# Scoring the chunks of two heads in one visit of TensorE, half of them in the ring's odd slot

## The chip, the cores and the metric

The kernel runs on one core of one Trainium2 chip. Its engines are TensorE (PE in the profile, its weight loads are PEld), VectorE (DVE), ScalarE (ACT), GpSimd (POOL) and SyncE (SP, which issues the DMAs). The metric is the device time of one execution in microseconds (us). Three runs of the kernel before gave a median of 1066.91 us (1066.91 to 1068.81).

## The reference

Sixteen sequences of 512 tokens with 128 features go through one layer. The input is normalised; an attention branch and a mixture-of-experts branch read it, and both are added to the input:

```python
xn = _layernorm(x)
# attention: 16 heads of 8; query block 0 (64 rows) sees all 512 keys,
# block i sees the key blocks i-1, i, i+1
p = softmax(q_block @ k_window.T / sqrt(8)); out = p @ v_window; out @ Wo + bo
# experts: 8 heads of 16, 16 experts, top 2 by softmax of t @ expert_emb
hmid = gelu(t @ W1 + b1); eo = hmid @ W2 + b2      # all experts, then the top 2 weighted and summed
return x + attention + experts
```

Before the softmax the kernel needs the maximum of each query row. It gets it from an extra pass of the scores, the *chunk scores*, whose only use is that maximum.

## The kernel before, in words

`over_batches` runs 16 sequences. Each has a gelu phase (`gelu_phase`) and a softmax phase (`softmax_phase`). A gelu phase works on the experts of one sequence and, beside them, on the chunk scores of the same sequence, on the end of the attention of the sequence before (`with_out`), and on the normalisation and projections of the sequence after (`early`). Of the 16 gelu phases the first has no `with_out` and the last no `early`; 14 have all of it. Each engine runs its own program in the order in which it is written out; semaphores tie them together. There is no scheduler.

PSUM has eight banks. `ring` holds four, two slots of two banks; `chunks` two (`s_bank`, `c_bank`); `u_bank` and `g_bank` one each. `Uses` counts, for each of these places, which use follows which: a use is claimed by waiting on the place's `free` semaphore, and read by waiting on its `full` semaphore.

A gelu phase has 16 steps i (`PAIRS`). In the rest of this text:

- H(n), `hidden` (line 940), n = 2i and 2i + 1: eight matmuls of 99 rows by 32 columns into ring slot n % 2. ACT then takes the whole slot through the gelu (line 567). H(n) waits for the gelu of n - 2 through `hid_ready`.
- C(i), `score_chunks` (line 920): the chunk scores of step i, in tiles of 64 by 64; twelve matmuls for an even i, eight for an odd one, into `chunks`. DVE reduces them to maxima (`take_max`, line 699), 1024 columns for an even i, 768 for an odd one, and frees `chunks` for the next step. Steps 2g and 2g + 1 belong to the same pair of heads g.
- `beside(i)`: for some steps another piece of PE work: the transposes of the attention output (`turn_o` at steps 1 and 3, `turn_back` at 5), the values (4), the output projection (6), the transpose of the normalised rows (7), the projections t, q, k (8, 9, 10), a transpose of maxima (11), the logits (13). `attend` runs at steps 0, 1 and 2. DVE or ACT reads each result. Steps 12, 14 and 15 have none.
- S(i - 3), `second` (line 953), from step 3 on: four fp32 matmuls of 128 rows by 32 columns from what the gelu left, into `u_bank` (even number) or `g_bank` (odd). DVE reads it in `gate_half` (line 731).

Around the change the order is:

```python
# PE, a step:   H(2i), C(i), beside(i), attend, S(i-3), H(2i+1)
# DVE, a step:  take_max(i), [join_max], what belongs to beside(i), gate_half(i-3)
```

PE's program for a step with no `beside` is thus H C S H. After the phase PE computes the scores again in the softmax phase, with the maxima subtracted, and ACT takes their exponential.

Of the kernel before, what the change touches and what calls it, by code (L numbers as in the profile page):

```python
# [8 lines left out]
ALU = mybir.AluOpType  # L9
# [8 lines left out]
BZ = 64  # L18
# [10 lines left out]
HALF = 64  # L29
# [50 lines left out]
LAG = 3  # L80

LEAD = 3
ATTEND_AT = {0: (0, 1, 2, 3), 1: (4, 5), 2: (6, 7)}
# [4 lines left out]

S, C, U, G = range(4)
PLACE = {"o0": U, "o1": G, "values": U, "back": G, "out": U, "xn": G, "t": U, "q": G, "k": U, "max0": G,
         "logits": G, "max1": S, "att0": U, "att1": G, "comb": C, "gates0": S, "gates1": C}

# [1 line left out]
def place(use):  # L96

    if use in PLACE:
        return PLACE[use]
    kind, n = use  # L100
    return {"ch": (S, S), "sec": (U, G)}[kind][n % 2]


def uses_of_gelu(with_out, early):

    beside = {VALUES: "values", MAX0: "max0"}
    if with_out:
        beside.update({TURN_O0: "o0", TURN_O1: "o1", TURN_BACK: "back", OUT: "out"})
    if early:
        beside.update({TURN_XN: "xn", PROJ_T: "t", PROJ_Q: "q", PROJ_K: "k", LOGITS: "logits"})  # L110
    order = ["att1"] if with_out else []
    for i in range(PAIRS):
        order.append(("ch", i))
        if i in beside:
            order.append(beside[i])
        if i >= LAG:
            order.append(("sec", i - LAG))
    return order
# [25 lines left out]
class Uses:  # L144


    def __init__(self):
        self.count, self.order = [Count() for _ in range(4)], [[] for _ in range(4)]

    def phase(self, order):  # L150
        for k in range(4):
            self.count[k].up(len(self.order[k]))
            self.order[k] = [use for use in order if place(use) == k]

# [21 lines left out]
def program(nc, x, first, weights, rows, biases, w1b1, minus_d, zeros_d, ones_d, out):  # L176
    with ExitStack() as ctx:
# [6 lines left out]
        def sem(name):  # L184
            return ctx.enter_context(nc.semaphore(name))
# [68 lines left out]
        ring = ps("ring", [P, 2, 2, N])  # L254
# [24 lines left out]
        g_full, g_free = sem("g_full"), sem("g_free")  # L279
        s_full, s_free = sem("s_full"), sem("s_free")  # L280
        c_full, c_free = sem("c_full"), sem("c_free")
        banks = (s_bank, c_bank, u_bank, g_bank)
        full, free = (s_full, c_full, u_full, g_full), (s_free, c_free, u_free, g_free)
        hid_ready, prob_ready = sem("hid_ready"), sem("prob_ready")
        halves_added = sem("halves_added")
        residual_ready, y_out = sem("residual_ready"), sem("y_out")
# [308 lines left out]
        def _(dve):  # L595
            step, x_s, r_s, pz_s, m_s, m_in_s, res_s, gates_s, mx_s = (Count() for _ in range(9))
            uses = Uses()
# [95 lines left out]

            def take_max(i):
                g = i // 2
                dve.wait_ge(s_full, uses.full(("ch", i)))
                n, to = ((8, 0), (6, 16))[i % 2]
                src = chunks[:, :, 0:n * BZ].rearrange("p a (n w) -> p a n w", w=BZ)
                nc.vector.tensor_reduce(  # L699
                    part_max[:, g % 4, to:to + 2 * n].rearrange("p (a n) -> p a n", a=2), src, AX.X,  # L700
                    ALU.max).then_inc(s_free, 1)

            def join_max(h):
                dve.wait_ge(s_free, uses.full(("ch", 8 * h + 7)))
                out = [mx[h][x][:, :].rearrange("p (g i) -> p g i", g=4) for x in range(2)]
                nc.vector.tensor_reduce(out[0][:, :, 0], part_max[:, :, 0:8], AX.X, ALU.max)
                for x, i, at, n, w in ((0, 3, 16, 2, 3), (1, 1, 8, 2, 3), (1, 5, 22, 2, 3), (1, 7, 14, 1, 2)):
                    src = part_max[:, :, at:at + n * w].rearrange("p g (n w) -> p g n w", n=n)
                    ins = nc.vector.tensor_reduce(out[x][:, :, i:i + n], src, AX.X, ALU.max)
                ins.then_inc(mx_ready, 1)  # L710
                dve.wait_ge(mx_ready, mx_s.up())
# [66 lines left out]
            def gelu_phase(with_out, early):  # L778
                gates_s.up(32)
                uses.phase(uses_of_gelu(with_out, early))  # L780
                for i in range(PAIRS):
                    take_max(i)
                    if i % 8 == 7:
                        join_max(i // 8)
                    if with_out and i == TURN_O0:
                        normalise_o(0)
                    if with_out and i == TURN_O1:
                        normalise_o(1)
                    if i == VALUES:
                        take_v()  # L790
                    if with_out and i == TURN_BACK:
                        take_oT()
                    if with_out and i == OUT:
                        finish()
                    if early and i == PROJ_T:
                        take_t()
                    if i == MAX0:
                        take_mT(0)
                    if early and i == LOGITS:
                        take_logits()  # L800
                    if with_out and i == max(ATTEND_AT):
                        take_o(1)
                    if early and i == STATS:
                        norm_stats()
                    if early and i == NORM:
                        normalise()
                    if i >= LAG:
                        gate_half(i - LAG)

            def prologue():  # L810
# [42 lines left out]
        def _(pe):  # L853
# [54 lines left out]
            def score_chunks(i, p):  # L908

                g = i // 2  # L910
                claim(("ch", i))
                if i == 0:
                    wait(pe, c_free, uses.count[C].now)
                for pieces in CHUNK_PIECES[i % 2]:
                    for crossed, (qb, k0, width, col) in enumerate(pieces):
                        lo = key_range(qb)[0] + k0
                        for ab in range(2):
                            rows = slice(HALF * ab, HALF * (ab + 1))
                            half = ab ^ crossed
                            ins = mm((s_bank, c_bank)[crossed][HALF * half:HALF * (half + 1), col:col + width],  # L920
                                     q_st[p][rows, g, qb * BZ:(qb + 1) * BZ], k_st[p][rows, g, lo:lo + width],
                                     start=True, stop=True)
                ins.then_inc(s_full, 1)

            def turn_max(h):
                at = place(f"max{h}")
# [57 lines left out]
            def attend(grp, ms):  # L984

                at = place(f"att{grp}")
                if 0 in ms:
                    claim(f"att{grp}")
                for m in ms:
                    for lo, width in query_runs(m):  # L990
                        n = next(k for k in range(2) if m in [a for a, _ in UNITS[k]])
                        col = dict(UNITS[n])[m] + n * UNIT_WIDTH[0]
                        off = 0 if lo == 0 else BZ
                        for q in range(4):
                            ins = mm(banks[at][32 * q:32 * (q + 1), lo:lo + width], v_dg[:, V_ORDER.index(m), 4 * grp + q, :],  # L995
                                     prob_half[grp][:, q, col + off:col + off + width],
                                     start=(m == 0), stop=(m == NBK - 1), skip_group_check=True)
                if NBK - 1 in ms:
                    ins.then_inc(full[at], 1)
# [106 lines left out]
            def next_hidden(gi, p, with_out):  # L1106
                if gi > 1:
                    pe.wait_ge(hid_ready, hid_s.at(gi - 1))
                elif with_out:
                    pe.wait_ge(prob_ready, prob_s.at(gi - 1))  # L1110
                hidden(gi, p)

            def gelu_phase(p, with_out, early, lead=0):

                uses.phase(uses_of_gelu(with_out, early))
                if lead == 0:
                    pe.wait_ge(t_in, t_in_s.up(16 * NTERM))
                for i in range(PAIRS):
                    if 2 * i >= lead:
                        next_hidden(2 * i, p, with_out)  # L1120
                    if with_out and i == 0:
                        attend(1, ATTEND_AT[i])
                    if i == 0:
                        pe.wait_ge(clear_in, clear_s.up(16 * 2))
                        pe.wait_ge(q_in, q_in_s.up(16 * NTERM))
                        pe.wait_ge(k_in, k_in_s.up(16 * NTERM))
                    score_chunks(i, p)
                    beside(i, with_out, early)
                    if with_out and i > 0 and i in ATTEND_AT:
                        attend(1, ATTEND_AT[i])  # L1130
                    if i >= LAG:
                        second(i - LAG)
                    if 2 * i + 1 >= lead:
                        next_hidden(2 * i + 1, p, with_out)

            def prologue():
# [90 lines left out]
```

## Time and profile before

| | us |
|---|---|
| median of three runs | 1066.91 |
| profiled execution, its own time | 1066.35 |
| its span in the trace | 1064.2 |
| PE busy | 993.2 (93%) |
| DVE busy | 862.2 (81%) |
| ACT busy | 796.9 (75%) |
| POOL busy | 430.6 (40%) |

The profiled execution is 0.56 us below the median, and its span 2.15 us below its own time. The phase read here is the one of a sequence in the middle, whose first H starts at 543.30 us of the span, and whose last gelu ends at 590.32. A line such as `584.45 0.86 PE ring L940 x16` in the chain of waits says that from 584.45 us on, for 0.86 us, the path that sets the end ran through 16 matmuls of line 940, that is two groups H. A sequence of them without a gap means that PE did nothing but follow its own program there. In a timeline a merged row gives the first start and the time to the last end, and in brackets the idle time ahead of it with what ended it. PE's busy time counts the modelled end of each matmul, which overlaps the next.

### The profile page before, as it was taken

To read this page: it belongs to the slowest core of one execution; us is meant where nothing else is said; L and a number is where in the kernel's file an instruction comes from. 1 tells how busy PE (TensorE), PEld (TensorE's weight loads), DVE (VectorE), ACT (ScalarE), POOL (GpSimd) and SP (SyncE) were. 2 spreads that over 40 slices of the span, in tenths; PEclk is the share of its full clock that TensorE was granted. 3 is DMA by queue.
4 is the path that set the end of the run, shared out by engine and by line. 5 is a ranking of instruction groups with operands and counts; after the bars stand their busy time and mean duration, and the time that the engine had idled before them with its cause. 6 is when DMAs were issued, how large, how long until landed. Compare 5 with 4: busy or idle time off the path is not lost.

```text
span 1064.2 us, 44326 instructions
## 1 busy us (share of the span) xinstructions
PE 993.2 (93%) x19776; PEld 485.6 (46%) x19776; DVE 862.2 (81%) x1540; ACT 796.9 (75%) x882; POOL 430.6 (40%) x405
## 2 busy tenths in 40 slices
PE   2799999999999999999999999999999999999997
PEld 1345444454444545445454444545445454444534
DVE  8788788887888788788887888888788887888781
ACT  2488686877868678696877968778696877968784
POOL 5172451715326172441715326172351715326121
PEclk8699999999999999999999999999999999999999
DMA  4955658464684745658465684745657565674720
GB/s 101 166 103 121 128 103 161 70 144 97 116 167 78 148 92 120 136 103 160 71 132 109 111 172 70 154 96 119 134 103 141 90 134 107 111 164 71 152 55 22
DMA packets 114195, 123.21 MB, mean 116 GB/s; under 512 B 19059, under 2 KB 80883, under 8 KB 113892
## 3 DMA queue, kind: packets, MB, share of 16 engines
q1 hardware_dynamic: 114006, 120.38, 57.5%
q8 instruction: 156, 2.56, 1.0%
q14 instruction: 33, 0.27, 0.1%
HBM read 10.29 MB, written 4.19 MB: 14 GB/s over the span
## 4 chain that ended last, share of the span: by engine, by line
PE 63%; DVE 18%; ACT 14%; issue 3%; POOL 1%; DMA 0%; SPq 0%; ACTq 0%; DVEq 0%; POOLq 0%
PE ring L940 14%; ACT arena L552 10%; PE u_bank L953 7%; DVE part_max L699 6%; PE chunks L920 6%; PE g_bank L953 6%; PE u_bank L995 5%; DVE gated L731 4%; PE ring L979 4%; PE g_bank L995 4%; PE u_bank L876 3%; PE u_bank L1030 3%; DVE v_dg L689 2%; ACT L552 2%; PE chunks L965 2%
## 5 line engine op out<-in xcount | busy, mean ns | idle before, releaser
L567 ACT ACTIVATE arena<-ring 128x1024 f32<-128x1024 f32 x512 | 498.3, 1022 | 231.2 <-PE ring L940 231.2
L473 POOL TENSOR_TENSOR gated<-gated 128x512 f32<-128x512 f32 x128 | 174.9, 1366 | 429.0 <-DVE gated L731 426.7
L699 DVE TENSOR_REDUCE part_max<-chunks 128x16 f32<-128x1024 f32 (+1 forms) x256 | 278.6, 1088 | 63.1 <-PE chunks L920 62.3
L940 PE MATMUL ring<-t_st,w_st 99*32 99x512 bf16 x4096 | 278.1, 383 | 10.7 <-DMA t_st<-t_parts 10.5
L552 ACT ACTIVATE arena<-ring 128x1024 f32<-128x1024 f32 (+1 forms) x256 | 217.5, 929 | 4.3 <-PE ring L979 0.5
L940 PEld LDWEIGHTS ring<-t_st,w_st 99*32 99x32 bf16 x4096 | 115.0, 96 | 197.7 <-issue 104.5
L953 PE MATMUL g_bank<-arena,weights 128*32 128x512 f32 (+1 forms) x1152 | 138.7, 553 | 0.0
L953 PE MATMUL u_bank<-arena,weights 128*32 128x512 f32 x1024 | 137.0, 601 | 0.0
L979 PE MATMUL ring<-q_st,k_st 64*64 64x64 bf16 (+2 forms) x4096 | 106.7, 217 | 19.3 <-ACT arena L552 16.2
L731 DVE SCALAR_TENSOR_TENSOR gated<-g_bank,first,gated 128x512 f32<-128x512 f32 x128 | 95.8, 748 | 27.4 <-PE g_bank L953 24.9
L731 DVE SCALAR_TENSOR_TENSOR gated<-u_bank,first,gated 128x512 f32<-128x512 f32 x128 | 95.8, 749 | 26.3 <-PE u_bank L953 24.2
L979 PEld LDWEIGHTS ring<-q_st,k_st 64*64 64x64 bf16 x4096 | 69.4, 106 | 104.2 <-ACT arena L552 71.7
L920 PE MATMUL chunks<-k_st,q_st 64*64 64x192 bf16 (+1 forms) x2560 | 99.9, 249 | 8.6 <-DVE part_max L699 6.6
L920 PEld LDWEIGHTS chunks<-k_st,q_st 64*64 64x64 bf16 x2560 | 47.9, 106 | 117.3 <-issue 88.8
L482 POOL TENSOR_TENSOR y<-y,bo 128x128 f32<-128x128 f32 x64 | 27.3, 458 | 96.3 <-DMA y<-in_x 96.3
L995 PE MATMUL u_bank<-arena,v_dg 128*32 128x64 f32 (+3 forms) x1664 | 65.4, 285 | 0.0
L995 PE MATMUL g_bank<-arena,v_dg 128*32 128x64 f32 (+3 forms) x1664 | 57.9, 282 | 0.1
L680 DVE COPY gates<-chunks 128x512 f32<-128x512 f32 x32 | 20.7, 686 | 33.7 <-PE chunks L895 33.7
L995 PEld LDWEIGHTS g_bank<-arena,v_dg 128*32 128x32 f32 x1664 | 37.4, 110 | 14.4 <-issue 2.5
L438 POOL TENSOR_TENSOR rstd<-var_eps,minus_half 128x4 f32<-128x4 f32 x16 | 16.3, 1019 | 67.8 <-DVE var_eps L619 67.8
L965 PE MATMUL chunks<-gated,weights 128*32 128x256 f32 x512 | 40.9, 391 | 0.0
L953 PEld LDWEIGHTS u_bank<-arena,weights 128*32 128x32 f32 x1024 | 26.1, 109 | 29.3 <-issue 26.4
(115 smaller groups left out, 1139.0 us busy)
## 6 DMA issues: line engine op xcount, KB each, us to landing
gated<-gates SPq DMA_DIRECT2D x256, 256.0 KB, 5.4
t_st<-t_parts SPq DMA_DIRECT2D x96, 128.0 KB, 4.5
q_st<-q_parts SPq DMA_DIRECT2D x96, 128.0 KB
k_st<-k_parts SPq DMA_DIRECT2D x96, 128.0 KB, 2.9
xt<-in_x SPq DMA_DIRECT2D x16, 256.0 KB, 5.0
y<-in_x SPq DMA_DIRECT2D x16, 256.0 KB, 3.9
out<-y SPq DMA_DIRECT2D x16, 256.0 KB, 5.6
q_st<-m_parts SPq DMA_DIRECT2D x192, 4.0 KB, 1.8
```

Source lines behind the costliest of these rows:

```text
L473: nc.gpsimd.tensor_tensor(gated[:, 2 * j, :], gated[:, 2 * j, :], gated[:, 2 * j + 1, :], ALU.add).then_inc(halves_added, 1)
L552: nc.scalar.activation(prob_half[g // 4][:, g % 4, at:at + UNIT_WIDTH[n]], src, ACT.Exp).then_inc(prob_ready, 1)
L567: nc.scalar.activation(hid[:, gi % G_RING, :, :], ring[:, gi % 2, :, :], ACT.Gelu).then_inc(hid_ready, 1)
L699: nc.vector.tensor_reduce(part_max[:, g % 4, to:to + 2 * n].rearrange("p (a n) -> p a n", a=2), src, AX.X, ALU.max).then_inc(s_free, 1)
L731: nc.vector.scalar_tensor_tensor(gated[:, n, :], banks[at][:, :], b2col[:, n % 2:n % 2 + 1], gated[:, n, :], ALU.add, ALU.mult).then_inc(f ...
L876: ins = mm(banks[at][cols, :], weight[:, cols], xnT[:, :], start=True, stop=True)
L920: ins = mm((s_bank, c_bank)[crossed][HALF * half:HALF * (half + 1), col:col + width], q_st[p][rows, g, qb * BZ:(qb + 1) * BZ], k_st[p][row ...
L940: ins = mm(ring[32 * q:32 * (q + 1), gi % 2, a, :], w1_st[:, t * P + 32 * q:t * P + 32 * (q + 1)], t_st[p][:, h, :], start=True, stop=True)
L953: ins = mm(banks[at][32 * a:32 * (a + 1), tok], w2_sb[:, t, :], hid[:, slot, a % 2, tok], start=True, stop=True)
L965: ins = mm(c_bank[32 * q:32 * (q + 1), tok], head_sum[:, group, :], gated[:, 8 * group + 2 * q, tok], start=(group == 0 and tok.start == 0 ...
L979: ins = mm(ring[HALF * half:HALF * (half + 1), n, bank, c0:c0 + width], k_st[p][rows, g, m * BZ:(m + 1) * BZ], q_st[p][rows, g, lo:lo + wi ...
L995: ins = mm(banks[at][32 * q:32 * (q + 1), lo:lo + width], v_dg[:, V_ORDER.index(m), 4 * grp + q, :], prob_half[grp][:, q, col + off:col + ...
```

## The change

Odd chunk scores go into ring slot 1 instead of `chunks`. They get a place of their own, R, with semaphores `r_full` and `r_free`. At an even step i PE computes C(i + 1), into ring slot 1, and right behind it C(i), into `chunks`. Odd steps have no chunk scores. Ring slot 1 is thus written by H(2i - 1), by C(i + 1) and by H(2i + 1) in turn. So C(i + 1) waits for the gelu of H(2i - 1), and H(2i + 1) waits for `r_free`, which DVE's `take_max(i + 1)` gives.

S(i - 3) stands at the head of an even step, ahead of H(2i); at an odd step it stays between the two groups. At step 0 `attend` is cut in two, half ahead of the chunk scores and half behind them. On DVE an even step begins with `gate_half(i - 3)`, then `take_max(i + 1)`, then `take_max(i)`; `join_max` moves from steps 7 and 15 to 6 and 14.

```diff
-    return {"ch": (S, S), "sec": (U, G)}[kind][n % 2]
+    return {"ch": (S, R), "sec": (U, G)}[kind][n % 2]
...
-        order.append(("ch", i))
+        if i % 2 == 0:
+            order += [("ch", i + 1), ("ch", i)]
...
-                src = chunks[:, :, 0:n * BZ].rearrange("p a (n w) -> p a n w", w=BZ)
+                src = (chunks, ring[:, 1, :, :])[i % 2][:, :, 0:n * BZ].rearrange("p a (n w) -> p a n w", w=BZ)
...
-                    take_max(i)
-                    if i % 8 == 7:
+                    if i % 2 == 0:
+                        if i >= LAG:
+                            gate_half(i - LAG)
+                        take_max(i + 1)
+                        take_max(i)
+                    if i % 8 == 6:
                         join_max(i // 8)
...
-                    if i >= LAG:
+                    if i >= LAG and i % 2 == 1:
                         gate_half(i - LAG)
...
-                            ins = mm((s_bank, c_bank)[crossed][HALF * half:HALF * (half + 1), col:col + width],
+                            bank = (ring[:, 1, crossed, :] if i % 2 else chunks[:, crossed, :])
+                            ins = mm(bank[HALF * half:HALF * (half + 1), col:col + width],
...
                 for i in range(PAIRS):
+                    even = i % 2 == 0
+                    if i >= LAG and even:
+                        second(i - LAG)
                     if 2 * i >= lead:
                         next_hidden(2 * i, p, with_out)
-                    if with_out and i == 0:
-                        attend(1, ATTEND_AT[i])
                     if i == 0:
+                        if with_out:
+                            attend(1, ATTEND_AT[0][:2])
+                            pe.wait_ge(prob_ready, prob_s.now)
...
-                    score_chunks(i, p)
+                    if even:
+                        if i > 0 or lead > 1:
+                            pe.wait_ge(hid_ready, hid_s.at(max(2 * i, 2 if lead > 1 else 0)))
+                        score_chunks(i + 1, p)
+                        score_chunks(i, p)
+                    if with_out and i == 0:
+                        attend(1, ATTEND_AT[0][2:])
                     beside(i, with_out, early)
                     if with_out and i > 0 and i in ATTEND_AT:
                         attend(1, ATTEND_AT[i])
-                    if i >= LAG:
+                    if i >= LAG and not even:
                         second(i - LAG)
                     if 2 * i + 1 >= lead:
+                        if even:
+                            pe.wait_ge(r_free, uses.full(("ch", i + 1)))
+                        elif i == 1:
+                            pe.wait_ge(r_free, uses.full(("ch", 1)))
                         next_hidden(2 * i + 1, p, with_out)
```

On PE, from S(9) in step 12 to C(15), before (L920 is the chunk scores, L953 S, L940 H, two groups in a row of 16, L885 the logits):

```order
L953 MATMUL g_bank<-arena,weights 32x512 x4
L940 MATMUL ring<-t_st,w_st 32x512 x16
L920 MATMUL chunks<-k_st,q_st 64x192 x8
L885 MATMUL g_bank<-first,t 32x128 x16
L953 MATMUL u_bank<-arena,weights 32x512 x4
L940 MATMUL ring<-t_st,w_st 32x512 x16
L920 MATMUL chunks<-k_st,q_st 64x192 x8
L920 MATMUL chunks<-k_st,q_st 64x128 x4
L953 MATMUL g_bank<-arena,weights 32x512 x4
L940 MATMUL ring<-t_st,w_st 32x512 x16
L920 MATMUL chunks<-k_st,q_st 64x192 x8
```

And from S(9) in step 12 to C(15) now (lines 8 further down: L928 chunk scores, L961 S, L948 H, L892 the logits):

```order
L961 MATMUL g_bank<-arena,weights 32x512 x4
L948 MATMUL ring<-t_st,w_st 32x512 x8
L928 MATMUL ring<-k_st,q_st 64x192 x8
L928 MATMUL chunks<-k_st,q_st 64x192 x8
L928 MATMUL chunks<-k_st,q_st 64x128 x4
L948 MATMUL ring<-t_st,w_st 32x512 x16
L892 MATMUL g_bank<-first,t 32x128 x16
L961 MATMUL u_bank<-arena,weights 32x512 x4
L948 MATMUL ring<-t_st,w_st 32x512 x8
L961 MATMUL g_bank<-arena,weights 32x512 x4
L948 MATMUL ring<-t_st,w_st 32x512 x8
L928 MATMUL ring<-k_st,q_st 64x192 x8
```

Where two visits of chunk scores stood apart there is one, and at step 12 nothing stands between it and the H that writes ring slot 1 again.

On DVE, steps 2 to 5, before (L737 copies the attention output, L624 normalises, L745 and L746 normalise the attention output of `turn_o`, L689 takes the values):

```order
L699 TENSOR_REDUCE part_max<-chunks 128x16
L737 COPY o_sb<-g_bank 128x512
L624 TENSOR_SCALAR xn<-xt,mean_var,rstd 128x128 x4
L699 TENSOR_REDUCE part_max<-chunks 128x12
L745 RECIPROCAL rden<-g_bank 128x32
L746 TENSOR_TENSOR o_tok<-g_bank,rden 128x4x64
L731 SCALAR_TENSOR_TENSOR gated<-u_bank,first,gated 128x512
L699 TENSOR_REDUCE part_max<-chunks 128x16
L689 TENSOR_TENSOR v_dg<-u_bank,rows 64x40x8
```

And now (L701 the maxima, L740 the copy, L626 normalising, L748 and L749 the attention output, L734 the gates, L691 the values):

```order
L701 TENSOR_REDUCE part_max<-ring 128x12
L701 TENSOR_REDUCE part_max<-chunks 128x16
L740 COPY o_sb<-g_bank 128x512
L626 TENSOR_SCALAR xn<-xt,mean_var,rstd 128x128 x4
L748 RECIPROCAL rden<-g_bank 128x32
L749 TENSOR_TENSOR o_tok<-g_bank,rden 128x4x64
L734 SCALAR_TENSOR_TENSOR gated<-u_bank,first,gated 128x512
L734 SCALAR_TENSOR_TENSOR gated<-g_bank,first,gated 128x512
L701 TENSOR_REDUCE part_max<-ring 128x12
L701 TENSOR_REDUCE part_max<-chunks 128x16
L691 TENSOR_TENSOR v_dg<-u_bank,rows 64x40x8
```

Two reductions stand ahead of the copy of the attention output and ahead of the values, where one stood.

## Rows read from the trace of the kernel before

**Rows 1.** The page's first part: busy time of each engine over the span.

```profile
PE 993.2 (93%) x19776; PEld 485.6 (46%) x19776; DVE 862.2 (81%) x1540; ACT 796.9 (75%) x882; POOL 430.6 (40%) x405
```

**Rows 2.** Busy time by stretch: from:to, length, engines, then PE's granted clock.

```profile
36.00:44.00 8.00, 6.41 (x76) 2.17 (x80) 6.18 (x18) 3.72 (x4) 1.02 (x1) 0.50 0.84 152
543.30:567.70 24.40, 23.44 (x468) 12.54 (x472) 20.75 (x46) 15.38 (x17) 3.57 (x3) 1.00 0.82 150
567.70:590.30 22.60, 22.28 (x361) 9.23 (x352) 18.66 (x30) 17.67 (x19) 17.94 (x16) 1.00 0.46 84
```

**Rows 3.** Chain of waits, second half of the phase: start, length, what.

```profile
567.27 0.87 PE ring L940 x16
...
577.27 0.32 PE chunks L920 x8
...
582.51 1.08 PE g_bank L885 x32
583.60 0.86 PE u_bank L953 x8
584.45 0.86 PE ring L940 x16
585.32 0.35 PE chunks L920 x12
585.66 0.99 PE g_bank L953 x8
...
587.53 0.29 PE chunks L920 x8
...
589.30 1.02 ACT arena L567
```

**Rows 4.** Chain of waits, first half of the phase.

```profile
543.30 0.55 PE ring L940 x8
543.84 1.41 PE g_bank L995 x40
...
547.29 0.59 PE u_bank L1010 x4
547.88 1.01 PE g_bank L995 x32
...
561.79 1.88 PE u_bank L1030 x64
```

**Rows 5.** Timeline: start, length, engine, line, operation, idle time ahead.

```profile
546.93 0.36 PE L920 MATMUL chunks<-k_st,q_st 64*64 64x192 bf16 x8 [0.35 <-DVE part_max L699]
...
551.30 0.68 DVE L737 COPY o_sb<-g_bank 128x512 f32<-128x512 f32 x1
...
555.30 1.15 PE L904 MATMUL u_bank<-weights,xnT 128*64 128x64 f32 x32 [0.25 <-DVE gated L731]
...
556.50 1.53 DVE L689 TENSOR_TENSOR v_dg<-u_bank,rows 64x320 f32<-64x320 f32 x4
...
578.74 1.11 PE L940 MATMUL ring<-t_st,w_st 99*32 99x512 bf16 x16
...
585.72 1.22 DVE L699 TENSOR_REDUCE part_max<-chunks 128x16 f32<-128x1024 f32 x1
...
586.86 0.74 DVE L731 SCALAR_TENSOR_TENSOR gated<-g_bank,first,gated 128x512 f32<-128x512 f32 x1
...
587.13 1.94 ACT L567 ACTIVATE arena<-ring 128x1024 f32<-128x1024 f32 x2 [0.27 <-PE ring L940]
...
587.88 0.96 DVE L699 TENSOR_REDUCE part_max<-chunks 128x12 f32<-128x768 f32 x1 [0.28 <-PE chunks L920]
```

**Rows 6.** Chain of waits, the last gelu phase: its first H, H(15), its last gelu.

```profile
990.67 0.55 PE ring L940 x8
...
1013.79 0.93 PE ring L940 x16
...
1032.32 1.02 ACT arena L567
```

More of the change, by code:

```diff
@@ L87 @@
 MAX0, LOGITS = 11, 13
-S, C, U, G = range(4)
+S, C, U, G, R = range(5)
 PLACE = {"o0": U, "o1": G, "values": U, "back": G, "out": U, "xn": G, "t": U, "q": G, "k": U, "max0": G,
@@ L147, in __init__ @@
     def __init__(self):
-        self.count, self.order = [Count() for _ in range(4)], [[] for _ in range(4)]
+        self.count, self.order = [Count() for _ in range(5)], [[] for _ in range(5)]
     def phase(self, order):
-        for k in range(4):
+        for k in range(5):
             self.count[k].up(len(self.order[k]))
@@ L281, in program @@
         c_full, c_free = sem("c_full"), sem("c_free")
+        r_full, r_free = sem("r_full"), sem("r_free")
         banks = (s_bank, c_bank, u_bank, g_bank)
-        full, free = (s_full, c_full, u_full, g_full), (s_free, c_free, u_free, g_free)
+        full, free = (s_full, c_full, u_full, g_full, r_full), (s_free, c_free, u_free, g_free, r_free)
         hid_ready, prob_ready = sem("hid_ready"), sem("prob_ready")
@@ L695, in take_max @@
                 g = i // 2
-                dve.wait_ge(s_full, uses.full(("ch", i)))
+                dve.wait_ge((s_full, r_full)[i % 2], uses.full(("ch", i)))
                 n, to = ((8, 0), (6, 16))[i % 2]
-                src = chunks[:, :, 0:n * BZ].rearrange("p a (n w) -> p a n w", w=BZ)
+                src = (chunks, ring[:, 1, :, :])[i % 2][:, :, 0:n * BZ].rearrange("p a (n w) -> p a n w", w=BZ)
                 nc.vector.tensor_reduce(
                     part_max[:, g % 4, to:to + 2 * n].rearrange("p (a n) -> p a n", a=2), src, AX.X,
-                    ALU.max).then_inc(s_free, 1)
+                    ALU.max).then_inc((s_free, r_free)[i % 2], 1)
             def join_max(h):
-                dve.wait_ge(s_free, uses.full(("ch", 8 * h + 7)))
+                dve.wait_ge(r_free, uses.full(("ch", 8 * h + 7)))
+                dve.wait_ge(s_free, uses.full(("ch", 8 * h + 6)))
                 out = [mx[h][x][:, :].rearrange("p (g i) -> p g i", g=4) for x in range(2)]
@@ L919, in score_chunks @@
                             half = ab ^ crossed
-                            ins = mm((s_bank, c_bank)[crossed][HALF * half:HALF * (half + 1), col:col + width],
+                            bank = (ring[:, 1, crossed, :] if i % 2 else chunks[:, crossed, :])
+                            ins = mm(bank[HALF * half:HALF * (half + 1), col:col + width],
                                      q_st[p][rows, g, qb * BZ:(qb + 1) * BZ], k_st[p][rows, g, lo:lo + width],
                                      start=True, stop=True)
-                ins.then_inc(s_full, 1)
+                ins.then_inc((s_full, r_full)[i % 2], 1)
             def turn_max(h):
```

## The prediction

> **What bounds the kernel now.** I read the page's busy times first: PE 93%, DVE 81%, ACT 75% [rows 1]; PE is the candidate, but with DVE so close a new wait of PE on DVE can be dear. Then the busy time by stretch: a middle gelu phase runs from 543.30 to 590.32, 47.02 us, and in it the busy records leave PE 0.96 us of 24.40 and 0.32 of 22.60, at a granted clock of 1.00 [rows 2]. Then the chain of waits, which tells what PE's time goes into. In the second half it is PE's own program, piece behind piece [rows 3]. Two groups H take 0.86, so 0.43 each. S takes 0.86 behind 32-column fp32 work and 0.99 behind a chunk visit: a change of tile shape costs 0.13. An even chunk visit takes 0.35, an odd one 0.29, each with its entry of 0.13. In the first half PE also waits for DVE: 0.35 us ahead of C(1), for the maxima of C(0), and 0.25 ahead of the values, for a gate [rows 5]. So the phase is PE's program plus a little over 1 us of waits, and the change is priced as a shorter program with other waits.
>
> **What is removed.** An odd chunk visit no longer stands by itself; its eight matmuls run in front of the even visit's twelve in the same tile shape. The visit of a pair is 0.29 + 0.35 - 0.13 = 0.51. At steps 9, 11, 13 and 15 two shape changes go (0.26 each); at 1, 3, 5 and 7 a 128x128 transpose follows anyway, so one goes (0.13). Together 4 x 0.26 + 4 x 0.13 = 1.56 us a phase. Today's waits on DVE go too, and the new order brings its own.
>
> One price here rests on no row: S straight behind H, which before never occurs. The nearest row is `attend`, also fp32 with 32 columns, straight behind an H: 1.41 for 832 columns [rows 4], and at the 0.86 for 512 columns of S [rows 3] these are 1.40, so there is no 0.13 in it; I take 0.86. The other end is 0.99, some nine times a phase, 1.2 us a phase. The Trainium skill, "TensorEngine Tiling (Array Packing)", Key Properties, says that a change of tiling mode drains TensorE, not a change of tile. By it H and S, both of 32 columns on all row groups, would share a mode and S would cost 0.86; charged as a change of mode it would be 0.99.
>
> **What is added.** Three waits of PE, each at the head of its queue, so that all later PE work stands behind it.
>
> *H(2i + 1) on `r_free`.* DVE starts the odd maxima 0.06 after the visit's last matmul (587.53 + 0.29, then 587.88), needs 0.96 [rows 3, 5], and PE restarts about 0.04 later: 1.05 after C(i + 1). Of that C(i) hides 0.22, which leaves 0.84 to what `beside(i)` offers: at step 0 half an `attend` (1.00), at 2 a quarter (0.94), the values 1.15, the output projection 1.88, t and k 0.99 each, as S behind a visit, which streams as many columns [rows 3 to 5]. All cover it. Steps 12 and 14 have nothing: 0.84 each in full.
>
> *C(i + 1) on the gelu of H(2i - 1).* A gelu takes 1.02, or 0.92 behind another (two in 1.94) [rows 3, 5]. From step 4 on S and H, 1.29, stand between and hide it. Step 2 has no S, only H. Counted from the phase's start, H(3) ends at 5.49 (0.55 + 0.54 + 0.51 + 1.00 + 0.43 + 0.43 + 0.59 + 1.01 + 0.43), its gelu at 6.55, H(4) at 5.93: with the semaphore C(3) starts at 6.60, a wait of 0.67.
>
> *Claims behind a later DVE.* DVE's records overlap by about 0.08 (585.72 + 1.22 against 586.86) [rows 5]. At step 3 the transpose needs `g_bank`, which the copy of `attend` (0.68) frees behind both maxima of the late step 2: these start at 6.95 and 7.81, the copy ends at 9.63, the transpose starts at 9.68; PE was ready at 6.60 + 0.51 + 0.94 + 0.86 = 8.91: 0.77. At step 5, S(2) needs `u_bank`, freed by the values' 1.53 [rows 5] behind gate(1) and two maxima. H(7) ends at 9.68 + 0.59 + 0.99 + 0.43 = 11.69, S(1) and H(8) at 12.98, so the maxima start at 13.33 and 14.19, the values at 15.33 and end at 16.86; PE is ready at 12.98 + 0.51 + 1.15 + 0.53 + 0.43 + 0.59 = 16.19: 0.70 with the semaphore. Smaller ones, found in the same way: 0.12 at step 8 (ACT's copy of the transposed rows), 0.04 at 10, 0.22 at 14 (DVE's two passes over the logits).
>
> **Laid out by stretch**, before from the starts of H [rows 3, 4, 5] plus 0.43:
>
> - H(0) to the end of H(15): before 567.70 - 543.30 = 24.40. Now sixteen H 7.10 (the first 0.55, the one behind the values 0.53), five S 4.69 (three behind transposes), four visits 2.04, `attend` 3.49 (in proportion to 1.41 and 1.01), four transposes 2.36 (0.59 each), values 1.15, output 1.88: 22.71. With 0.67 + 0.77 + 0.70 of waits 24.85: +0.45.
> - to the end of H(23): before 578.74 + 0.43 - 567.70 = 11.47. Now S, H, visit, t, two H, q, S, H: 5.80 and 0.12; the same with k and the transposed maxima in place of t and q: 5.16 and 0.04. The maxima take 0.22: behind C(11) (577.59) they and S took 1.15 up to 578.74. 11.12 in all: -0.35.
> - to the end of H(27): before 584.88 - 579.17 = 5.71. Now S, H, visit, three H, logits 0.97 (1.08 less most of a change of shape), S: 4.92, and the bare 0.84: 5.76, +0.05.
> - to the end of the last gelu: before 590.32 - 584.88 = 5.44. Now two S, four H, visit: 3.95, with 0.22 and 0.84: 5.01. ACT, which sat idle in the bare step and has the last gelus packed behind one another, ends 1.18 later instead of 1.05: 6.19, +0.75.
>
> That is +0.90 a phase. A group that starts out of a wait took 0.07 longer (0.36 at 546.93 against 0.29) [rows 3, 5]; seven such starts are 0 to 0.5, I take half: **+1.15 a phase**, times 14 phases with all their work, **16.1**.
>
> The last phase has no t, k, transposed rows or logits: steps 8 and 10 are bare too. Before, its H(15) ends 23.55 after its start and its last gelu 19.12 later [rows 6]. Now 24.65 (the same sum without the transposed rows, and with S(4) 0.5 behind the output's reader on DVE), and four pairs of 0.86 + 0.43 + 0.51 + 0.84 + 0.86 + 0.86 + 0.43 = 4.79, the transposed maxima 0.22, the tail 1.18: 20.56. With restarts **+3**. The first phase has bare steps 0, 2 and 6, but runs its start at half clock [rows 2] and loses its wait on C(0)'s maxima; bounds 0 and 4, I take **+2**. The softmax phases start from the last gelu and keep their order: 0. Loads of the next sequence wait on POOL's splits, whose inputs come no later than POOL is free; 0, bound +0.5 a phase.
>
> Sum: 16.1 + 3 + 2 = 21.1 on the profiled execution's 1066.35 = 1087.5; the median is 0.56 above that execution: **1088 us**. Its own range: with the three waits of the first half halved, 1072; with S at 0.99 behind H, 1106.
>
> **Rivals.**
>
> *Faster: the first half does not pay.* PE's waits at steps 2, 3 and 5 (2.14 a phase, with restarts 2.3) would be absent if DVE got through its pairs of maxima while PE works. For it: DVE is busy 20.75 of 24.40 there [rows 2], so it has 3.6 of slack, and PE no longer meets DVE at odd steps. Against: the three claims are for results that stand behind both maxima in DVE's written order. Then a phase is 1.15 - 2.3 = -1.15, 15 of them -17: 1050. It decides if the transpose of step 3 starts within 0.1 of the H ahead of it. 0.13.
>
> *No change: waits and savings balance.* If a change of shape is dearer than 0.13 by 0.1, twelve of them pay the 1.15: 1067. For it: 0.13 is read from one kind of neighbour. Against: the same 0.13 on entry explains 0.29 and 0.35. 0.07.
>
> *Dearer: every even step shows its reduction.* If DVE falls behind by one gate (0.74) at steps 0 to 10, the cover is gone there: up to 0.84 x 6 = 5.0 a phase, over 15 phases 76: 1164; half of it 1125. For it: at DVE 81% there is little room. Against: the covers above are longer than 0.84, and DVE enters steps 8 and 10 free. 0.08. The Trainium skill, "Perfetto Trace Analysis", Matmuls, asks that independent matmul groups rotate through PSUM banks so that the evacuation of one overlaps the matmuls of the next. Slot 1 breaks that rule here at each even step, and by the rule this rival would be the forecast; the rows say that work on other banks fills six of the eight gaps.
>
> **Chances.** Forecast 0.72, faster 0.13, no change 0.07, dearer 0.08. Within 0.2%, 2.1 us, the two kernels cannot be told apart. So slower by more than that 0.80, same 0.07, faster 0.13. The range 1066 to 1106 leaves out the faster case and the worse part of the dearer one, and holds the bounds of S behind H, of the restarts and of the odd phases.
>
> **What would show it.** In a middle phase: one visit of 20 chunk matmuls per pair in about 0.51; S at 0.86 behind H; PE idle by 0.84 ahead of H(25) and H(29), ended by the maxima of `ring`; idle by about 0.7 ahead of C(3) (ACT), ahead of the transpose of step 3 and ahead of S(2) (DVE); the phase 48.2 long instead of 47.02; ACT's wait for the ring larger. It is wrong if PE finds DVE done at steps 3 and 5, if H behind a bare visit starts sooner than 1.0 after C(i + 1), or if the softmax phases change their length.

## The result and the profile after

The changed kernel takes 1110.24 us (median of four, 1109.72 to 1110.97) where the kernel before takes 1066.96: the ratio is 1.0401, with a 95% interval of 1.0387 to 1.0414. It is slower by 43 us. The forecast had the side, the places of the long waits and nearly their idle time, and half the size: 21 us.

The page's first part, to be laid beside [rows 1]:

```profile
PE 981.8 (89%) x19776; PEld 484.5 (44%) x19776; DVE 860.3 (78%) x1540; ACT 805.0 (73%) x882; POOL 430.7 (39%) x405
```

PE is busy 11.4 us less than before and the span is 44.7 us longer (1108.9): what is added is idle time of PE. Busy time by stretch of a middle gelu phase, first half and second half, in the columns of [rows 2]:

```profile
565.42:590.70 25.28, 23.05 (x465) 12.31 (x464) 20.70 (x46) 15.59 (x17) 5.24 (x7) 1.00 0.79 150
590.70:614.94 24.24, 21.92 (x361) 9.20 (x360) 19.07 (x32) 18.01 (x19) 18.25 (x16) 1.00 0.47 88
```

The phase is 49.52 us long instead of 47.02, and PE is idle in 4.55 of it instead of 1.28. The granted clock is 1.00 in both halves, as before. The next phase's first H starts at 631.82, so the softmax phase takes 16.88; before it takes 607.20 - 590.32 = 16.88 too. The chain of waits through the second half, whose counterpart is [rows 3]:

```profile
590.73 1.06 PE g_bank L961 x8
591.79 0.43 PE ring L948 x8
592.23 0.29 PE ring L928 x8
592.52 0.22 PE chunks L928 x12
592.74 0.99 PE u_bank L883 x8
593.73 0.90 PE ring L948 x16
594.63 0.86 PE g_bank L883 x8
595.49 0.95 PE u_bank L961 x8
...
604.14 0.90 DVE part_max L701
605.05 0.04 issue
605.09 1.05 PE ring L948 x16
...
608.57 1.11 PE g_bank L961 x8
609.67 0.03 issue
609.70 0.75 DVE gated L734
610.45 0.92 DVE part_max L701
611.38 0.04 issue
611.42 0.65 PE ring L948 x8
```

Up to step 9 it is PE's program as forecast: the merged visit takes 0.29 + 0.22, and t, two H and q follow without a hole. In the steps without cover the chain leaves PE and goes through DVE. The groups that stand behind such a hole count longer in the chain: two H 1.05 where they took 0.86, one H 0.65 where it took 0.45, S 1.11 where it takes 0.86. The idle time itself is in the timeline, in the brackets:

```profile
605.09 1.05 PE L948 MATMUL ring<-t_st,w_st 99*32 99x512 bf16 x16 [0.85 <-DVE part_max L701]
...
611.42 1.05 PE L948 MATMUL ring<-t_st,w_st 99*32 99x512 bf16 x16 [0.84 <-DVE part_max L701]
```

A bracket counts from the modelled end of the group ahead. Where nothing waits, the next group starts before that end. Two places in the kernel before, H behind a chunk visit and H behind S:

```profile
545.19 0.41 PE L920 MATMUL chunks<-k_st,q_st 64*64 64x192 bf16 x12
545.53 1.05 PE L940 MATMUL ring<-t_st,w_st 99*32 99x512 bf16 x16
...
587.75 1.06 PE L953 MATMUL u_bank<-arena,weights 128*32 128x512 f32 x8
588.64 0.62 PE L940 MATMUL ring<-t_st,w_st 99*32 99x512 bf16 x8
```

Behind S, which also has tiles of 32 columns, H starts 0.17 before the end (588.81). Behind the visit, where the tile shape changes, it starts only 0.07 before it (545.60). A wait takes away this overlap too. So it costs its bracket and 0.17 to 0.18 more between groups of 32 columns, or its bracket and 0.07 more where the shape changes anyway.

### The profile page after: what moved, and what is told of

Read it like the earlier page. It is cut to its first block, busy times and chain, and to the rows that moved or that the text cites. A ratio compares the mean times of both kernels' runs of the same rounds, so it can differ in the third digit from the quotient of the medians.

```text
span 1108.9 us, 44629 instructions
## 1 busy us (share of the span) xinstructions
PE 981.8 (89%) x19776; PEld 484.5 (44%) x19776; DVE 860.3 (78%) x1540; ACT 805.0 (73%) x882; POOL 430.7 (39%) x405
## 4 chain that ended last, share of the span: by engine, by line
PE 57%; DVE 22%; ACT 16%; issue 3%; POOL 1%; DMA 0%; SPq 0%; ACTq 0%; DVEq 0%; POOLq 0%
PE ring L948 13%; ACT arena L554 9%; DVE part_max L701 9%; PE g_bank L961 7%; PE u_bank L961 6%; PE u_bank L1003 5%; DVE gated L734 5%; ACT arena L569 4%; PE g_bank L1003 4%; PE ring L987 4%; PE u_bank L883 3%; PE u_bank L1038 3%; PE ring L928 2%; DVE v_dg L691 2%; ACT L554 2%
## 5 line engine op out<-in xcount | busy, mean ns | idle before, releaser
L569 ACT ACTIVATE arena<-ring 128x1024 f32<-128x1024 f32 x512 | 506.4, 1023 | 259.4 <-PE ring L948 254.9
L948 PE MATMUL ring<-t_st,w_st 99*32 99x512 bf16 x4096 | 294.2, 384 | 41.4 <-DVE part_max L701 30.8
L948 PEld LDWEIGHTS ring<-t_st,w_st 99*32 99x32 bf16 x4096 | 103.5, 97 | 244.4 <-issue 110.7
L701 DVE TENSOR_REDUCE part_max<-chunks 128x16 f32<-128x1024 f32 x128 | 155.4, 1214 | 0.0
L734 DVE SCALAR_TENSOR_TENSOR gated<-g_bank,first,gated 128x512 f32<-128x512 f32 x128 | 96.1, 751 | 69.0 <-PE g_bank L961 68.2
L961 PE MATMUL u_bank<-arena,weights 128*32 128x512 f32 x1024 | 136.8, 603 | 13.7 <-DVE v_dg L691 12.9
L961 PE MATMUL g_bank<-arena,weights 128*32 128x512 f32 (+1 forms) x1152 | 140.4, 556 | 4.3 <-DVE z L649 3.9
L734 DVE SCALAR_TENSOR_TENSOR gated<-u_bank,first,gated 128x512 f32<-128x512 f32 x128 | 96.0, 750 | 61.8 <-PE u_bank L961 60.5
L701 DVE TENSOR_REDUCE part_max<-ring 128x12 f32<-128x768 f32 x128 | 122.6, 957 | 23.1 <-PE ring L928 23.1
L1003 PE MATMUL g_bank<-arena,v_dg 128*32 128x64 f32 (+3 forms) x1664 | 61.0, 283 | 0.1
L928 PE MATMUL ring<-k_st,q_st 64*64 64x192 bf16 x1024 | 46.3, 256 | 12.4 <-ACT arena L569 10.6
L928 PE MATMUL chunks<-k_st,q_st 64*64 64x192 bf16 (+1 forms) x1536 | 50.6, 236 | 0.0
L928 PEld LDWEIGHTS ring<-k_st,q_st 64*64 64x64 bf16 x1024 | 18.6, 105 | 66.6 <-ACT arena L569 52.9
L961 PEld LDWEIGHTS u_bank<-arena,weights 128*32 128x32 f32 x1024 | 25.6, 109 | 49.6 <-DVE v_dg L691 16.9
L682 DVE COPY gates<-chunks 128x512 f32<-128x512 f32 x32 | 20.7, 686 | 33.2 <-PE chunks L902 33.2
```

The costliest lines, as they stand in the source:

```text
L569: nc.scalar.activation(hid[:, gi % G_RING, :, :], ring[:, gi % 2, :, :], ACT.Gelu).then_inc(hid_ready, 1)
L701: nc.vector.tensor_reduce(part_max[:, g % 4, to:to + 2 * n].rearrange("p (a n) -> p a n", a=2), src, AX.X, ALU.max).then_inc((s_free, r_fr ...
L734: nc.vector.scalar_tensor_tensor(gated[:, n, :], banks[at][:, :], b2col[:, n % 2:n % 2 + 1], gated[:, n, :], ALU.add, ALU.mult).then_inc(f ...
L928: ins = mm(bank[HALF * half:HALF * (half + 1), col:col + width], q_st[p][rows, g, qb * BZ:(qb + 1) * BZ], k_st[p][rows, g, lo:lo + width], ...
L948: ins = mm(ring[32 * q:32 * (q + 1), gi % 2, a, :], w1_st[:, t * P + 32 * q:t * P + 32 * (q + 1)], t_st[p][:, h, :], start=True, stop=True)
L961: ins = mm(banks[at][32 * a:32 * (a + 1), tok], w2_sb[:, t, :], hid[:, slot, a % 2, tok], start=True, stop=True)
```

## The experiments

Theory W says that the loss is made of waits of PE on DVE and ACT, each of which costs its idle time and about 0.2 us more. Rival S (not to be taken for the groups S) says that it lies in the order itself: seconds in front, gates in front, visits merged. Twelve kernels were run, each timed beside the kernel before on the same chip (1066.99 to 1067.58 there).

**The price of one wait.** The kernel before, where the last H of each phase also waits for maxima that nothing else needs there:

```diff
+                    if i == 15:
+                        pe.wait_ge(s_free, uses.full(("ch", i)))
                     if 2 * i + 1 >= lead:
                         next_hidden(2 * i + 1, p, with_out)
```

> The restart by itself: the kernel before, where only H(31), the last group of a phase, also waits for the maxima of C(15). By the rows of before these are done 1.06 behind C(15), and S(12) takes 0.99: 0.07 of idle time a phase, and the end of the phase hangs on H(31). Theory W (idle time plus 0.2 until the pipeline is filled again): 0.2 to 0.27 a phase, 16 phases, +3.2 to +4.3, 1070.4 to 1071.5. The pricing of the prediction (0.07 idle and 0 to 0.07): +1.1 to +2.2, 1068.3 to 1069.4.

Measured: 1073.62, ratio 1.0057 (1.0043 to 1.0072), +6 us. The timeline at the end of a phase (start, length, engine, line, operation, idle time ahead):

```profile
588.88 1.07 PE L953 MATMUL u_bank<-arena,weights 128*32 128x512 f32 x8
589.00 0.96 DVE L699 TENSOR_REDUCE part_max<-chunks 128x12 f32<-128x768 f32 x1 [0.28 <-PE chunks L920]
...
590.02 0.61 PE L940 MATMUL ring<-t_st,w_st 99*32 99x512 bf16 x8
...
590.68 1.02 ACT L567 ACTIVATE arena<-ring 128x1024 f32<-128x1024 f32 x1 [0.48 <-PE ring L940]
```

S ends at 589.95 and H starts at 590.02: by these records hardly any idle time. Yet ACT, which begins when H's result is there, starts 1.68 behind the start of the maxima. In the kernel before it is 1.42 (587.88 and 589.30, [rows 3, 5]). So a wait that shows 0.07 of idle costs 0.26, and it is the start on ACT that says so, not the modelled end of a matmul. Of the 14 middle phases of this trace 13 are longer by as much, 0.26 to 0.27. That is Theory W's price of one wait (0.2 to 0.27), and it makes 4.2 us in 16 phases. The median is 2 us above W's range all the same, and why is not settled. Ten of the 15 softmax phases of the trace keep their length, and the others are up to 0.94 longer. Behind the phase shown the softmax phase is 0.09 longer, and the chain runs through the transposed maxima and the transfer that places them, no longer through ACT:

```profile
596.35 3.33 DMA q_st<-m_parts
599.68 0.04 issue
599.72 0.42 PE ring L979 x20
```

The same with waits in three steps (`if i in (12, 14, 15)`):

> The kernel before, with one wait added: at the bare steps 12, 14 and 15 H(2i + 1) also waits for the maxima of C(i), which nothing else needs there. By the rows of before the idle time alone is 0.33 us at 12 and 14 (maxima done 1.32 behind C, S 0.99) and 0.07 at 15, so 0.73 a phase. Theory W (a wait of TensorE costs its idle time and, on top, about 0.2 us until the first result of the group behind it, since the group cannot overlap with the one ahead): 0.73 + 3 x 0.2 = 1.33 a phase, 16 phases, about +21 us, 1088. The pricing of the prediction (0 to 0.07 a restart): +12 to +15, 1079 to 1082. If a wait is free of any restart and ScalarE's lead swallows the idle time: within 5 us of 1067.

Measured: 1088.33, 1.0193 (1.0175 to 1.0212). That is W's number, and the middle phases are 1.29 longer where W had 1.33. The chain at the end of a phase shows the length behind each wait, 1.05 for two H and 0.64 for one, here all behind S, a group of 32 columns too:

```profile
596.51 1.21 DVE part_max L699
597.73 0.04 issue
597.77 1.05 PE ring L940 x16
...
599.16 0.97 DVE part_max L699
600.13 0.04 issue
600.17 0.64 PE ring L940 x8
```

The idle time was not all as expected: at step 12 it was 0.58 instead of 0.33, since those maxima stand behind a late gate, and the 0.14 of idle ahead of the logits went. That these two nearly cancel is luck.

**Do the odd maxima carry the loss?** Both kernels with the odd maxima shortened; the sequence of waits stays:

```diff
+                if i % 2:
+                    src = src[:, :, :, 0:8]
                 nc.vector.tensor_reduce(
```

> The changed kernel with the odd maxima taken over the first 8 of each 64 columns (the rest of the maximum is left out), 96 elements a row instead of 768, so about 0.3 us instead of 0.96. All waits, semaphores and matmuls stay. Theory W: r_free comes 0.65 sooner, the claims of steps 3 and 5 too; 2.5 to 3 us a phase come back: 1062 to 1072. If the loss sits in the order of TensorE's own work (seconds in front, merged visits, ring slot shared with ScalarE): 1095 to 1110.

> Control for the run before it: the kernel before with the same short odd maxima (the same part of the maximum left out). TensorE waits little for odd maxima there: 1060 to 1067. Theory W: the difference between the two runs shrinks from 43 to below 10 us. Rival: it stays above 30.

Measured: the changed kernel 1071.95, 1.0050 (1.0035 to 1.0065); the control 1063.26, 0.9964 (0.9951 to 0.9977). The difference of 43 us between the two orders shrinks to 8.7 us when one reduction becomes 0.7 us shorter. That settles the larger part: some 35 of the 43 us hang on how long DVE takes over the odd maxima while PE, directly or through the claims behind them, waits. Both numbers are inside the ranges expected. What is left includes the short waits: in the chain of the shortened changed kernel one H still counts 0.64, behind a reduction of which only 0.23 is on the path:

```profile
588.73 0.23 DVE part_max L703
588.96 0.04 issue
589.00 0.64 PE ring L950 x8
```

**One part alone.** On the kernel before, only the seconds and gates of even steps go to the head of the step:

```diff
                 for i in range(PAIRS):
+                    if i >= LAG and i % 2 == 0:
+                        second(i - LAG)
                     if 2 * i >= lead:
...
-                    if i >= LAG:
+                    if i >= LAG and i % 2:
                         second(i - LAG)
```

> One part of the change alone, on the kernel before: the seconds and gates of even steps stand at the head of the step, the chunk visits stay apart and in their own banks. Theory W: no new wait of TensorE on another engine, as many changes of tile shape, so 1064 to 1071. Rival S (the reordered seconds themselves cost, by S behind H or by gates that hold up the maxima): S 0.13 or more dearer some nine times a phase, +15 to +20, 1082 to 1087.

Measured: 1088.20, 1.0196 (1.0179 to 1.0214). Theory W's number missed; this part alone costs 21 us, which is rival S's number. But the reason that rival S gave for it does not hold: S behind H takes 0.86 where it does not wait (at 582.42 in this kernel's chain of waits), and the loss is again made of waits, the most frequent one on another engine:

```profile
588.86 0.62 PE L942 MATMUL ring<-t_st,w_st 99*32 99x512 bf16 x8
589.40 0.41 PE L922 MATMUL chunks<-k_st,q_st 64*64 64x192 bf16 x12
589.75 0.61 PE L942 MATMUL ring<-t_st,w_st 99*32 99x512 bf16 x8
590.59 0.61 PE L942 MATMUL ring<-t_st,w_st 99*32 99x512 bf16 x8 [0.23 <-ACT arena L567]
```

With S in front of an even step, only the chunk visit is left among the three groups H of a bare step and the step behind it; the third needs the ring slot of the first, whose gelu has not ended. The old order H C S H gave ACT that time. S at the head of a step also meets DVE sooner: idle 0.37 for the attention output and 0.25 for the logits in the same phase. The middle phases are 1.17 longer, which is most of the 21 us; the diff shows PE's part, and the gates move on DVE in the same way. In the changed kernel this cadence is there too, but its waits on the odd maxima fall in the same place, so the 21 us of this run cannot be added to the rest.

The gate alone, the other way round (odd maxima ahead of the gate, changed kernel):

```diff
                     if i % 2 == 0:
+                        take_max(i + 1)
                         if i >= LAG:
                             gate_half(i - LAG)
-                        take_max(i + 1)
                         take_max(i)
```

> The changed kernel with the odd maxima ahead of the gate on VectorE at even steps. Rival S in its second form: it is the gate, moved in front of the maxima, that holds r_free up. Then 0.3 to 0.7 a pair come back, 1070 to 1095. Theory W: the maxima can start only behind C(i + 1), when the gate is nearly done; 0.05 in a bare step and 0.3 at step 4, at most 0.5 a phase: 1102 to 1111.

Measured: 1136.62, 1.0657 (1.0642 to 1.0673). Neither expectation held, but rival S falls here: the gate in front is not what holds `r_free` up, and the idle time ahead of H(25) and H(29) stays 0.84. In front the gate fills time in which DVE waits for the visit (DVE's idle time ahead of the odd maxima is 126.5 us in this run, 23.1 in the changed kernel); behind them, it pushes the even maxima and the reader that PE waits for:

```profile
606.35 0.96 DVE part_max L701
607.31 0.66 DVE gated L734
607.97 1.13 DVE part_max L701
609.10 0.67 DVE t L631
609.77 0.04 issue
609.81 1.06 PE u_bank L961 x8
```

**Cover for the bare steps.** In the changed kernel q, k and the logits go to steps 10, 12 and 14. (At an even step S now claims `g_bank` ahead of them, so the table of uses lists it first.)

```diff
-TURN_XN, PROJ_T, PROJ_Q, PROJ_K = 7, 8, 9, 10
-MAX0, LOGITS = 11, 13
+TURN_XN, PROJ_T, PROJ_Q, PROJ_K = 7, 8, 10, 12
+MAX0, LOGITS = 11, 14
```

> The changed kernel with work behind every pair of visits: the projections q and k stand at steps 10 and 12 instead of 9 and 10, the logits at 14 instead of 13. Theory W: the two bare waits of a phase (0.84 idle and 0.2 restart each) and the wait of S(11) for the logits (0.44 and 0.2) go, 2.1 to 2.7 a phase in 15 phases: -31 to -40, 1070 to 1079. If only idle time counts: 1.7 a phase, -25, 1085. Rival S (the loss is in the order of the seconds and the merged visits, not in the waits): 1105 to 1112.

Measured: 1099.22, 1.0300 (1.0283 to 1.0317): 11 us come back, not 31 to 40, and neither of the other two expectations fits. The two bare waits are gone from the chain, but without q at step 9 PE now meets the reader of t behind both maxima:

```profile
585.47 0.75 DVE gated L733
586.22 2.05 DVE part_max L700 x2
588.27 0.67 DVE t L630
588.93 0.04 issue
588.98 1.06 PE u_bank L960 x8
```

> Control for the run with covers: the kernel before with q, k and logits at steps 10, 12 and 14. No wait of TensorE is covered by it there; 1064 to 1072 if the moves themselves are free. If the later logits and k hold up the softmax phase (GpSimd's split of k, the routing): 1075 or more, and the covers' gain in the changed kernel is understated by as much.

Measured: 1117.54, 1.0476 (1.0459 to 1.0494). As a control it failed: in the old order S stands right behind `beside`, and q and the logits, now at even steps, use S's own bank. PE waits for their readers at once and stands idle 0.81 ahead of S for ACT's copy of q, and 1.64 for DVE's pass over the logits. It says nothing of the cost of the moves in the changed kernel.

**DVE's order.** In the changed kernel the even maxima go behind the readers of `beside`:

```diff
-                        take_max(i)
-                    if i % 8 == 6:
-                        join_max(i // 8)
...
+                    if i % 2 == 0:
+                        take_max(i)
+                    if i % 8 == 6:
+                        join_max(i // 8)
                     if early and i == STATS:
```

> The changed kernel with another order on VectorE at even steps: odd maxima, then what reads the piece beside (the copy of attend at 2, the values at 4, t at 8, the output at 6), then the even maxima, which nobody needs soon. Theory W: the waits of step 3 (0.8) and step 5 (0.7) go in large part, each with its restart, but S(1) at step 4 meets the normalised attention output later, about 0.5: net -1.0 a phase, 15 phases: 1095, within 1087 to 1102. If VectorE's order is not what TensorE waits for in the first half: 1108 to 1112.

Measured: 1112.47, 1.0427 (1.0411 to 1.0444); nothing came back, where 1087 to 1102 was expected. The waits of steps 3 and 5 did go, but the even maxima and the normalising then stood ahead of the next reader, and the wait came up one or two claims later (0.69 ahead of S(1) at step 4, 0.35 ahead of S(3) at step 6). The wait ahead of H(25) also grew, from 0.85 to 1.20. DVE, busy in 20.7 of the 25.3 us of this half in the changed kernel, only moved the wait.

Both together, with the even maxima put off only at steps 2, 4 and 8 and the normalising at step 5 (`NORM = 5`):

> The changed kernel with both repairs made to fit each other: q, k and logits at steps 10, 12 and 14 as in the run with covers, and on VectorE the even maxima of steps 2, 4 and 8 behind the readers of attend, values and t (those of step 4 only behind the transposed attention output of step 5), normalising moved from step 2 to step 5. Theory W: gone are the two bare waits and the logits' wait (2.1 to 2.7 a phase, of which the run with covers kept 1.0 because the wait for t came up at step 9), that wait for t, and the waits of steps 3 and 5 (0.8 and 0.7 with restarts): 3 to 4.5 a phase in 14 phases, -42 to -63: 1050 to 1070. If waits only move on to the next claim, as with the readers first: 1090 to 1100.

Measured: 1077.19, 1.0099 (1.0077 to 1.0121). 33 of the 43 us are back, and the middle phase is 47.03 long (546.19 to 593.22), what it was before the change. The median is 7 us above the expected range. In the trace the first and the last phase, which have less to cover with, are still 2.0 and 2.7 longer than before; the rest lies in a few longer softmax phases and behind the last phase, and is not explained.

**Two more steps.** H(3) ahead of `attend` at step 1, then also `join_max(0)` behind the output's reader:

```diff
-                    if with_out and i > 0 and i in ATTEND_AT:
+                    if with_out and i == 2:
                         attend(1, ATTEND_AT[i])
...
                         next_hidden(2 * i + 1, p, with_out)
+                    if with_out and i == 1:
+                        attend(1, ATTEND_AT[i])
```

> The run with covers and VectorE's order, and at step 1 H(3) stands ahead of attend instead of behind it, so that its gelu is done when C(3) wants ring slot 1. Theory W: the wait of step 2 (0.67 and restart) goes in 15 phases, -10, 1067; but the chain of that run ends at VectorE in step 7 (S(4) waits for the output's reader behind two maxima and the join), and where that keeps its time nothing comes back: 1077. Between the two, 1067 to 1077.

> The run before it, and join_max(0) at step 7 behind the output's reader instead of at step 6 ahead of it: 0.6 us of VectorE leave the path to S(4). Theory W: what attend and the join give back together is 0.7 to 1.3 a phase against the run with covers and VectorE's order, 1058 to 1067. If VectorE's total work in the first half is the bound, whatever its order: 1072 to 1077.

Measured: 1068.45, 1.0012 (1.0000 to 1.0023), and 1064.67, 0.9978 (0.9964 to 0.9991), both in the ranges expected. The last one is below the kernel before, by 2.5 us over 10 runs; the whole interval is below 1. Its middle phases are 0.78 or more shorter than before in all sequences but one (the one at 541.77 to 588.38, 46.61 long, is 0.41 shorter). Its first and last phase are still longer by 3.2 and 1.7, and its softmax phases together by 4.9. So an order with merged visits can be a little faster once nearly every wait they bring is covered. That the merging itself is what gains is not shown: the later `attend`, join and normalising were not tried on the order before.

## Why the prediction was half right

It failed in what it charged for a group that starts out of a wait, and in two smaller terms, so the mechanism was right and its sizes were not. By its own steps, with the middle phase:

- *The shorter program.* Right in its parts. The merged visit is 0.29 + 0.22 = 0.51. S straight behind H, priced at 0.86 against a bound of 0.99, takes 0.86 where it does not wait (the shortened and the covered kernels have it in most steps). The Trainium skill's rule on tiling modes ("TensorEngine Tiling (Array Packing)", Key Properties) came out on the same side.
- *The waits and where they stand.* Right in place and nearly in idle time: 0.85 and 0.84 ahead of H(25) and H(29) (0.84 each forecast); C(3) starts at 6.65 after the phase's start (6.60), the transpose of step 3 at 9.89 (9.68), S(2) at 17.16 (16.91). Softmax phases unchanged.
- *The restart.* Here it failed: "seven such starts are 0 to 0.5, I take half". Behind each wait the group counts longer in the chain, and not by half of 0.07: two H by 0.19, one H by 0.20, S(11) by 0.25, S(5) by 0.20, S(7) by 0.15, S(2) by 0.12 over the sum's 0.95, C(3) by 0.10, the transpose by 0.04. That is 1.25 a phase where 0.25 was taken. The row from which 0.07 was read, C(1) behind a wait at 0.36 against 0.29, holds for groups that stand behind a change of tile shape, as most of these do. S(5), S(7) and S(11) stand behind H, without such a change; they lose most or all of the overlap. The run with one wait and no other change measures that price by itself: 0.26 at ACT's start for 0.07 of idle time.
- *H straight out of a visit.* A term that the sum left out. Of the 0.19 and 0.20 just named only some 0.07 to 0.1 is the wait: without one, two H behind a visit count 0.98 (545.60 to 546.58 in the kernel before) and one H 0.55 (589.81 to 590.36 in the run with seconds in front), so 0.12 is the change of tile shape. The sum charges this to S behind a visit (0.99) and to H behind the values (0.53), but takes 0.43 for each H in the bare steps 12 and 14. So of the 1.25 about 0.24 is this, and about 1.0 the restart.
- *The small terms.* The transposed maxima, sized at 0.22, count 0.43: the 1.15 from which 0.22 was read runs to the start of the next H, which comes 0.24 before the end of S. H(5) comes 0.1 late behind the quarter of `attend`, which was to cover it, and S(6) 0.06 late behind the reader of t. S(11) stands idle 0.26, near the 0.22 forecast. With the restart and the visits' exits the phase is +2.50 instead of +1.15; 14 phases make 19 of the missing us.
- *The first and the last phase.* Taken at +2 and +3, measured +5.5 (the exponentials behind the first phase start at 85.08 instead of 79.63) and +4.2 (46.89 from first H to last gelu instead of 42.67). Both have more bare steps. In the last phase H stands idle 0.84 at steps 8, 10, 12 and 14, as forecast, and pays the restart and the visit's exit each time. In the first S(2) also stands idle 1.35 for the values.

Of the rivals, none came true. "Dearer" named a delay at every even step; the waits stayed where the cover was short. The Trainium skill's rule on rotating banks ("Perfetto Trace Analysis", Matmuls) points the right way here, and the rows bound it: where t, k, half an `attend`, the values or the output projection (0.99 and more) stood behind the visit, the H that reuses the slot started at most 0.03 late.

The Trainium skill, "TensorE: Matmul & The Clock Gate", Single matmul latency, puts a single bf16 matmul over the whole array at (398 + N) / 2.4 ns at the full clock, so 166 ns over its streaming time. The overlap of 0.17 to 0.18 us between groups of 32 columns is near it. That a wait exposes this latency, and this latency alone, is argued, not shown; with the wait H's weight loads also start only then (590.01 for matmuls at 590.02 in the run with one wait), and no run parts the two.

## What to carry to other kernels

A round trip from TensorE to another engine and back costs its idle time and the overlap with the group ahead, here 0.17 to 0.18 us between groups of 32 columns and 0.07 across a change of tile shape, even where the idle time reads as nothing. Count the waits of a new order, not only their length, before trading them for changes of tile shape at 0.13, and price both ends of a visit. An order that takes a buffer for two uses needs its cover laid out step by step, on the engine that empties it as well as on TensorE; moving one piece of cover uncovers the place that it came from.

## What the runs showed that I had not expected

Seconds moved in front of the even step cost 21 us by themselves, in good part since in the old order they were what kept three groups H from meeting in a ring of two slots. And the transfer that places the maxima of the second half has little slack in the softmax phase: the 0.26 us that one wait adds at the end of a gelu phase put it on the path behind the phase shown.
